# Values and sums of an attention kernel in 128x32 column tiles, queries ordered by parity

**Trace summary.** How to read it: one execution, slowest core, us unless ns; L and a number is a source line. 1 busy time by engine, 2 the same in 40 slices (tenths; PEclk the granted TensorE clock), 3 DMA queues, 4 the chain that set the end, 5 groups by cost and what they waited for, 6 DMA issues and landing times.

```text
span 2263.9 us, 48866 instructions; the slowest of 8 cores (2250.7 to 2263.9 us)
## 1 busy us (share of the span) xinstructions
PE 2119.7 (94%) x17712; PEld 1053.3 (47%) x17712; DVE 821.2 (36%) x1018; ACT 1937.8 (86%) x2050; POOL 119.3 (5%) x125
## 2 busy tenths in 40 slices
PE   3999999989798999999999999999999999999597
PEld 1455455445244545545345545455344545554243
DVE  1345344455576554121242222221343221122532
ACT  0699899989898999999999999999999999999000
POOL 0000010000010000010110000010120000010300
PEclk9999999999999999999999999999999999999799
DMA  9766665345776552243311111243211112242247
GB/s 162 169 136 127 116 160 129 97 110 122 193 185 191 167 157 98 94 127 108 99 15 41 51 52 62 90 128 116 71 25 52 43 48 71 90 136 94 56 158 251
DMA packets 117444, 248.68 MB, mean 110 GB/s; under 512 B 51424, under 2 KB 51680, under 8 KB 116192
## 3 DMA queue, kind: packets, MB, share of 16 engines
q1 hardware_dynamic: 113760, 224.59, 36.5%
q0 software_dynamic: 3456, 20.97, 4.7%
HBM read 218.26 MB, written 35.65 MB: 112 GB/s over the span
## 4 chain that ended last, share of the span: by engine, by line
PE 63%; ACT 19%; issue 6%; DMA 5%; DVE 4%; SPq 1%; ACTq 0%; POOL 0%; another core or an unknown queue 0%; DVEq 0%; POOLq 0%
PE psO L732 26%; ACT PT L765 19%; PE psF L638 16%; PE psS L706 10%; PE psS L683 5%; PE psS L708 4%; PE psF L683 2%; DMA wq<-qout 2%; DMA Wk_sb<-Wk 1%; DMA Wch<-W 1%; DMA gscr<-gacc 1%; DVE x L806 1%; DMA grow<-gscr 0%; SPq L470 0%; ACTq L764 0%
## 5 line engine op out<-in xcount | busy, mean ns | idle before, releaser
L765 ACT ACTIVATE PT<-psS 128x1024 bf16<-128x1024 f32 x2048 | 1936.3, 1036 | 159.2 <-PE psS L708 138.5
L732 PE MATMUL psO<-PT,V 64*128 64x512 bf16 x8192 | 1319.4, 377 | 13.1 <-DVE o_sb L896 11.7
L706 PE MATMUL psS<-Q,K 64*128 64x512 bf16 x2048 | 769.2, 376 | 40.6 <-ACT PT L765 18.3
L708 PE MATMUL psS<-Q,K 64*128 64x512 bf16 x2048 | 778.3, 380 | 0.0
L732 PEld LDWEIGHTS psO<-PT,V 64*128 64x128 bf16 x8192 | 498.9, 94 | 379.8 <-issue 138.2
L706 PEld LDWEIGHTS psS<-Q,K 64*128 64x128 bf16 x2048 | 190.5, 93 | 460.5 <-issue 413.3
L638 PE MATMUL psF<-x1T,ring 64*128 64x512 bf16 x1536 | 303.7, 377 | 5.9 <-DVE hT L809 5.0
L638 PE MATMUL psF<-ring,hT 64*128 64x512 bf16 x1536 | 277.7, 376 | 1.0 <-DVE hT L809 1.0
L903 DVE RECIPROCAL rec<-o_sb 64x128 f32<-64x128 f32 x256 | 215.5, 903 | 4.5
L708 PEld LDWEIGHTS psS<-Q,K 64*128 64x128 bf16 x2048 | 190.7, 93 | 38.5 <-issue 1.4
L809 DVE TENSOR_SCALAR hT<-psF,b1c 128x512 bf16<-128x512 f32 x106 | 74.7, 746 | 336.8 <-PE psF L638 326.6
(11 more groups left out here) (69 smaller groups left out, 803.0 us busy)
## 6 DMA issues: line engine op xcount, KB each, us to landing
ring<-wq SPq DMA_DIRECT2D x192, 512.0 KB, 3.4
Wch<-W SPq DMA_DIRECT2D x128, 512.0 KB, 6.3
wq<-qout SPq DMA_DIRECT2D x64, 256.0 KB, 5.3
Q<-qs SPq DMA_DIRECT2D x64, 128.0 KB, 4.5
x<-x POOLq DMA_DIRECT2D x16, 512.0 KB, 10.6
y<-x SPq DMA_DIRECT2D x16, 512.0 KB, 3.7
xT<-xT POOLq DMA_DIRECT2D x4, 1024.0 KB, 36.2
qs<-stg SPq DMA_DIRECT2D x32, 128.0 KB, 3.5
```

The lines of the kernel that those rows point to most:

```text
L706: e.matmul(psS[:, at:at + 512], K[0:64, g * 128:g * 128 + 128], Q[0:64, q:q + 512], start=True, stop=True, tile_position=(0, 0))
L708: e.matmul(psS[:, at + 512:at + 1024], K[64:128, g * 128:g * 128 + 128], Q[64:128, q:q + 512], start=True, stop=True, tile_position=(64, 0 ...
L732: return e.matmul(psO[:, half * 512:half * 512 + 512], V[lo:lo + 64, v:v + 128], PT[lo:lo + 64, at:at + 512], start=(g == 0 and side == 0 ...
L765: e.activation(PT[:, (s % PTR) * 1024:(s % PTR) * 1024 + 1024], psS[:, (s % 2) * 1024:(s % 2) * 1024 + 1024], AF.Exp, scale=SOFT_SCALE).th ...
```

**Starting point.**

| | before |
|---|---|
| timed executions | 2485.1 and 2501.98 us, median 2493.54 |
| profiled execution | 2265.49 us, its span 2263.9 us |
| spans of the 8 cores in it | 2250.7 to 2263.9 us |
| granted TensorE clock of the cores in it | 0.984 to 0.987 |
| PE busy | 2119.7 us, 94%, 17712 matmuls |
| PEld (weight loads) busy | 1053.3 us, 47% |
| ACT busy | 1937.8 us, 86% |
| DVE busy | 821.2 us, 36% |
| POOL busy | 119.3 us, 5% |
| chain of waits that ended last | PE 63%, ACT 19%, issue 6%, DMA 5%, DVE 4% |

**Task.**

```python
scale = 1.0 / sqrt(D)                                  # D = 1024
Q = (x @ Wq + bq) * scale; K = (x @ Wk + bk) * scale; V = x @ Wv + bv
Qr = transpose(Q.reshape(B * H, dk, L), (0, 2, 1))     # dk = 64, L = 8192
Kr = K.reshape(B * H, dk, L)
w = softmax(Qr @ Kr)
Vr = transpose(V.reshape(B * H, dv, L), (0, 2, 1))
a = (w @ Vr).reshape(B, L, D) @ Wo + bo
x = layernorm(x + a)
h = relu(x @ quantize(W1).T + b1)
x = layernorm(x + h @ quantize(W2).T + b2)
```

**Change tried.** Values and sums get matmuls of their own. The values of a key group are eight matmuls of 128 rows and 32 columns, and the sums four, with a 128x32 tile of ones; each of the four column tiles (at partition 0, 32, 64 and 96) is one matmul of a set of four. A key group's values and sums are issued in one piece, in the odd step, where before they were two units, one per step. In psO the two query halves lie one above the other (partitions 0 to 63 and 64 to 127), in one bank; psU, another bank, holds the sums of each quarter. VectorE copies both, swaps neighbouring quarters of the sums, adds them, inverts in four pieces and writes the tile with one multiplication. So that this one multiplication writes A2, the columns of Wq and bq are ordered by parity on the host. V has half its former size, and comes with one DMA where it took two.

```diff
-RECS = 8
+RECS = 4
+NORMS = RECS + 3
 def value_units(s):
...
-        if r < 7:
-            out += [(p, 0, r - 5), (p, 1, r - 5)]
-        else:
-            g, second = (r - 3) // 2, (r - 3) % 2
-            out.append((p, g, (g + 1 + second) % 2))
+        if r in (5, 6):
+            out.append((p, r - 5))
+        elif 7 <= r <= STEPS + 1 and r % 2 == 1:
+            out.append((p, (r - 3) // 2))
...
-                top = 0 if r in (5, 6) else 3 if r in (3, 4) else 2
+                top = 0 if r in (5, 6) else 3 if r in (3, 4) else 1 if r % 2 else 2
...
-            def values(p, g, side):
+            def values(p, g):
...
-                if side != side_now[0]:
-                    e.wait_ge(pV, done_units[0])
-                    side_now[0] = side
-
-                def one(half, odd, upper):
-                    lo = 64 * upper
-                    v = ((2 * m + odd) * 8 + fb) * 128
+                def weights(half, odd):
                     at = ((2 * g + half) % PTR) * 1024 + odd * 512
-                    return e.matmul(psO[:, half * 512:half * 512 + 512],
-                                    V[lo:lo + 64, v:v + 128], PT[lo:lo + 64, at:at + 512], start=(g == 0 and side == 0 and odd == 0),
-                                    stop=(g == 31 and side == 1 and odd == 1), tile_position=(lo, 0))
+                    return PT[:, at:at + 512]
 
                 for odd in range(2):
-                    one(0, odd, side)
-                    last = one(1, odd, 1 - side)
+                    v = fb * 512 + (2 * m + odd) * 64
+                    for half in range(2):
+                        for part in range(2):
+                            at = 64 * half + 32 * part
+                            e.matmul(psO[at:at + 32, :], V[:, v + 32 * part:v + 32 * part + 32], weights(half, odd),
+                                     start=(g == 0 and odd == 0), stop=(g == 31 and odd == 1),
+                                     tile_position=(0, at))
+                for half in range(2):
+                    for odd in range(2):
+                        at = 64 * half + 32 * odd
+                        last = e.matmul(psU[at:at + 32, :], ones[:, :], weights(half, odd),
+                                        start=(g == 0), stop=(g == 31), tile_position=(0, at))
                 last.then_inc(pV, 1)
...
+                e.tensor_copy(o_sb[:, :], psO[:, :])
+                e.tensor_copy(u_sb[:, :], psU[:, :]).then_inc(vO, 1)
+
+            def swap_quarters(p):
+
+                e.wait_ge(vO, p + 1)
+                for q in range(4):
+                    a, b = 32 * q, 32 * (q ^ 1)
+                    e.tensor_copy(t_sb[a:a + 32, :], u_sb[b:b + 32, :]).then_inc(vSwap, 1)
+
+            def add_quarters(p):
+
+                e.wait_ge(vSwap, 4 * (p + 1))
+                e.tensor_tensor(u_sb[:, :], u_sb[:, :], t_sb[:, :], ALU.add).then_inc(vSum, 1)
 
             def invert(p, k):
...
-                e.reciprocal(rec[:, c:c + 1024 // RECS], o_sb[64:128, c:c + 1024 // RECS]).then_inc(vRec, 1)
-
-            def divide(p, par):
-
-                if par == 0:
-                    e.wait_ge(vRec, RECS * (p + 1))
-                e.tensor_tensor(AP(A2, par * 64 * 4096 + (p % NP) * 64, [[4096, 64], [512, 8], [1, 64]]),
-                                AP(o_sb, par, [[1024, 64], [2, 8], [16, 64]]),
-                                AP(rec, par, [[1024, 64], [2, 8], [16, 64]]), ALU.mult).then_inc(vMul, 1)
+                e.wait_ge(vSum, p + 1)
+                c = k * (512 // RECS)
+                e.reciprocal(rec[:, c:c + 512 // RECS], u_sb[:, c:c + 512 // RECS]).then_inc(vRec, 1)
+
+            def divide(p):
+
+                e.wait_ge(vRec, RECS * (p + 1))
+                e.tensor_tensor(AP(A2, (p % NP) * 64, [[4096, 128], [512, 8], [1, 64]]),
+                                o_sb[:, :], rec[:, :], ALU.mult).then_inc(vMul, 1)
...
+    def parted(w):
+
+        return f32(w).reshape(-1, 64, 8, 2).transpose(0, 3, 2, 1).reshape(-1, 1024)
```

More of the change, by code:

```diff
@@ L61, in value_units @@
         r = s - STEPS * p
-        if not (0 <= p < NB * NP and 5 <= r <= STEPS + 2):
+        if not 0 <= p < NB * NP:
             continue
-        if r < 7:
-            out += [(p, 0, r - 5), (p, 1, r - 5)]
-        else:
-            g, second = (r - 3) // 2, (r - 3) % 2
-            out.append((p, g, (g + 1 + second) % 2))
+        if r in (5, 6):
+            out.append((p, r - 5))
+        elif 7 <= r <= STEPS + 1 and r % 2 == 1:
+            out.append((p, (r - 3) // 2))
     return out
 def value_count(p, g):
-    return 2 * (32 * p + g) + 2 + (g == 0)
+    return 32 * p + g + 1
 def is_switch(group, k):
@@ L145, in side_plan @@
         s = STEPS * (p + 1) + 4
-        for k in range(RECS + 2):
+        for k in range(NORMS):
             while not is_free(s, False):
@@ L162 @@
 NORM, PREP = side_plan()
-NORMED = {p: s for s, (p, k) in NORM.items() if k == RECS + 1}
+NORMED = {p: s for s, (p, k) in NORM.items() if k == NORMS - 1}
 assert all(NORMED[NP * h - 1] < HSTEPS * h + O_AT for h in range(1, NB))
@@ L228, in build_nc @@
     K = alloc("K", [128, 4096], BF16)
-    V = alloc("V", [128, 8192], BF16)
+    V = alloc("V", [128, 4096], BF16)
+    ones = alloc("ones", [128, 32], BF16)
     Q = alloc("Q", [128, QR * 1024], BF16)
     PT = alloc("PT", [128, PTR * 1024], BF16)
-    o_sb = alloc("o_sb", [128, 1024], F32)
-    rec = alloc("rec", [64, 1024], F32)
+    o_sb = alloc("o_sb", [128, 512], F32)
+    u_sb = alloc("u_sb", [128, 512], F32)
+    t_sb = alloc("t_sb", [128, 512], F32)
+    rec = alloc("rec", [128, 512], F32)
     A2 = alloc("A2", [128, 4096], BF16)
@@ L275, in build_nc @@
         psS = E(nc.psum_tensor("psS", [128, 2048], F32))
-        psO = E(nc.psum_tensor("psO", [128, 1024], F32))
+        psO = E(nc.psum_tensor("psO", [128, 512], F32))
+        psU = E(nc.psum_tensor("psU", [128, 512], F32))
         psF = E(nc.psum_tensor("psF", [128, 1024], F32))
@@ L302, in build_nc @@
         vInit, vEv, vO, vRec, vMul = sem("vInit"), sem("vEv"), sem("vO"), sem("vRec"), sem("vMul")
+        vSwap, vSum = sem("vSwap"), sem("vSum")
         vPrep, vGacc, vX1bf, vLn1, vY = sem("vPrep"), sem("vGacc"), sem("vX1bf"), sem("vLn1"), sem("vY")
@@ L442, in load_kv @@
                 e.wait_ge(pV, value_count(p, 8 * m + 7))
-                for j in (2 * m, 2 * m + 1):
-                    e.dma_start(AP(V, j * 1024, [[8192, 128], [128, 8], [1, 64]]),
-                                AP(vsh, h * 524288 + j * 64, [[4096, 128], [512, 8], [1, 64]])).then_inc(sV[m], 16)
+                e.dma_start(AP(V, m * 128, [[4096, 128], [512, 8], [1, 128]]),
+                            AP(vsh, h * 524288 + m * 128, [[4096, 128], [512, 8], [1, 128]])).then_inc(sV[m], 16)
             def load_chunk(c):
@@ L608, in group_inputs @@
                         e.wait_ge(sW["o"], 16)
-                    e.wait_ge(vMul, 2 * (NP * h + 2 * i + 2))
+                    e.wait_ge(vMul, NP * h + 2 * i + 2)
                 if kind == "f1":
@@ L709, in scores @@
                          start=True, stop=True, tile_position=(64, 0)).then_inc(pS, 1)
-            side_now, done_units = [0], [0]
-            def values(p, g, side):
+            def values(p, g):
                 h, m, fb = p // NP, g // 8, g % 8
-                if g == 0 and side == 0:
-                    if p >= 1:
-                        e.wait_ge(vO, p)
+                if g == 0 and p == 0:
+                    e.wait_ge(vInit, 2)
+                if g == 0 and p >= 1:
+                    e.wait_ge(vO, p)
@@ L720, in values @@
                 if p % NP == 0 and h >= 1 and fb == 0:
-                    e.wait_ge(sV[m], 32 * h)
+                    e.wait_ge(sV[m], 16 * h)
                 if p == NB * NP - 1 and g >= 30:
                     e.wait_ge(aExp, STEPS * p + 2 * g + 2)
-                if side != side_now[0]:
-                    e.wait_ge(pV, done_units[0])
-                    side_now[0] = side
-                def one(half, odd, upper):
-                    lo = 64 * upper
-                    v = ((2 * m + odd) * 8 + fb) * 128
+                def weights(half, odd):
@@ L739, in values @@
+                for half in range(2):
[3 more added lines that the diff above has]
+                                        start=(g == 0), stop=(g == 31), tile_position=(0, at))
                 last.then_inc(pV, 1)
-                done_units[0] += 1
             for G in range(NPRO):
@@ L749, in _ @@
                     next(fill)
-                for p, g, side in value_units(s):
-                    values(p, g, side)
+                for p, g in value_units(s):
+                    values(p, g)
             for _ in fill:
@@ L779, in _ @@
             e.memset(warm[0:1, 0:8], 0.0).then_inc(vInit, 1)
-            e.memset(AP(V, 64, [[8192, 128], [128, 64], [1, 64]]), 1.0)
+            e.memset(ones[:, :], 1.0).then_inc(vInit, 1)
             def evacuate(G):
@@ L790, in evacuate @@
```

(41 more changed lines are left out.)

**Predicted.** The prediction took TensorE, at a lower clock in the timed runs, to bound the steps: 2493 us, less 270 for saved matmul slots, plus 170 for changes of tiling, gives 2393 us, range 2290 to 2630.

**After the run.** The kernel now needs 1.6% more time.

The changed kernel takes 2304.25 us (median of 11 executions), the kernel before 2276.43 us (median of 10). The remaining eight of the changed kernel took 2301 to 2315 us, mean 2304.4, and the remaining six of the kernel before 2259 to 2284 us, mean 2268.2, like its profiled execution. Their ratio is 1.0159, 95% interval 1.0126 to 1.0193: slower by 1.6%.

The account below looks back on a forecast made before the run.

Parts of the forecast that it names:

- A slot less per group, 0.215 us: Values and sums per key tile: three slots of 32-column matmuls replace four pairs, saving 220 us at full clock.
- Two changes of tiling for 150 to 180 ns: TensorE leaving and re-entering the 64-row form per key tile was to cost 150 to 180 ns together, some 170 us.
- The strongest case against the forecast: Both tiling changes show whole tail and part of a weight load: 460 us, 2680 us; that or half way, chance 0.36.
- TensorE then bounds the steps, and what it saves counts in full: In the 2048 steps of timed runs, a lower clock makes TensorE the bound, so its whole saving, about 270 us, counts.
- The pace that the sum started from: Timed executions of 2493.5 us, with steps of about 1.1 us, were taken as the starting time before the change.
- The stretch of 400 to 700 us as a sample of a lower clock: This profile stretch, granted 0.96 with 284 exponentials of 1056 ns, was taken to show TensorE's lower clock in timed runs.
- VectorE off the path: VectorE halves its reciprocals (903 ns each), adds five small operations, and at 36% busy does not set the time.
- ScalarE as the bound under about 2200 us: ScalarE's exponentials, 1936.3 us in the steps, would hold the kernel's time above about 2200 us.
- the stretched saving: The saved slot in 1024 key tiles was raised from 220 us to about 270 us at the timed runs' pace.

**Why the prediction was wrong.**

The prediction said: 220 us of matmul streams fall away (270 at the slower pace of the timed executions), two changes of tiling per key group take some 170 us back, and TensorE bounds the steps, so 4% faster. It came out 1.6% slower, 2304 us against 2268 (means of the executions that are compared).

The main cause is the price of the changes of tiling. Before, everything in the 2048 steps (one exponential each, two steps for a group of 256 keys) ran in tiles of 64 rows. Now values and sums use 128x32 tiles between scores and fillers (projections and feed-forward layer) of 64 rows, and at each of the two borders per group of keys the next matmul starts 306 to 316 ns after the last one. Within a form that time is one slot, 215 ns. Over 1024 groups the borders cost 193 us of the 220 that were saved. The other part is waiting, as far as the starts tell: what is neither slot nor border grew by 66 us, and that turned the 27 us left into a loss of 39 (the spans of the profiled executions, 2263.9 and 2302.7 us).

Three runs bear the first part out. With the same three slots at the same place in 64-row form, so that no tiling changes, the kernel took 2194.25 us, 110 less. With the work of a group cut in two pieces, so that there are four borders in place of two, it took 2394.18 us, 90 more. With matmuls of 128x128 at the same place the borders cost the same 0.1 us each, and with their fourth slot the kernel took 2437.7 us: it is the change of form that costs, not the 32 columns. (The first and the last of these give results that are not the layer's, and each is one execution.)

Point by point:

- **A slot less per group, 0.215 us: right.** Four 128x32 matmuls ran at once, twelve in three slots, and the count of slots fell from 8496 to 7472, which is 220 us. The Trainium skill, "TensorEngine Tiling (Array Packing)", Key Properties, says that tiles work independently; the trace agrees.
- **Two changes of tiling for 150 to 180 ns: right mechanism, size a little short.** They took about 190 ns, 193 us in all against 170. The same section of the Trainium skill says that a change of mode drains the engine. The runs show a loss at every border, of 0.09 to 0.11 us each, which is less than the 0.16 us by which a matmul outlasts its slot. The strongest case against the forecast, 450 ns per group and 2680 us, did not come.
- **"TensorE then bounds the steps, and what it saves counts in full": this step failed, and with it the sign.** Of the two steps of a key group, TensorE bounds only the one that holds the values. Values and sums came in one piece of three slots and two borders, 0.84 us, in every odd step, with scores buffered only two deep. The exponential that follows such a step started 1083 ns after the one before it, and the other 935 ns, near the 921 ns at which exponentials follow back to back. Steps without values were 67 before and 1025 after; what is neither slot nor border grew there from 31 to 183 us, and fell from 168 to 83 us in the steps with values. So the saving came with waits for ScalarE, a term that the sum put at nothing; that the whole 66 us are such waits is argued from these starts. Moving the fillers out of the steps with the values gave 30 us back, 2274.04 us. What makes the rest of the 66 us was not tried apart.
- **The pace that the sum started from: wrong, 50 us.** It took the two executions timed ahead, 2493.5 us, for the kernel's usual pace, and stretched the saving from 220 to 270 us. That TensorE runs at a lower clock in such executions is borne out by one of 2509.81 us, whose cores had a granted clock of 0.84 to 0.88. But six of its ten executions took 2259 to 2284 us, and the profiled one, 2265.49 us, had a granted clock of 0.985. There steps of 963 ns (1500 to 2000 us) lie near ScalarE's 921, so less of a saving can count.
- **The stretch of 400 to 700 us as a sample of a lower clock: misread.** It held 284 exponentials, 1056 ns each, at a granted clock of 0.96, which is 4% less clock for 10% more time. In slices of 25 us, eight of the twelve ran at a clock of 1.00 with 26 to 28 exponentials; the shortfall lies in the other four, where TensorE was busy for only 17 to 20 of 25 us. One slice of each kind: its length, busy us (and instructions) of PE, PEld, DVE, ACT and POOL, then the granted clock, the DMA share and GB/s:
```profile
500.00:525.00 25.00, 24.66 (x220) 12.67 (x218) 12.89 (x15) 24.03 (x26) 0.00 (x0) 1.00 0.67 183
...
600.00:625.00 25.00, 19.37 (x129) 7.29 (x129) 18.29 (x21) 17.26 (x19) 0.00 (x0) 0.82 0.72 171
```
- **VectorE off the path: right.** Its reciprocals fell from 215.5 to 108.4 us and its busy time from 821 to 750, and its share of the chain of waits that ended last was 4% before and after.
- **ScalarE as the bound under about 2200 us: near.** With values and sums in 64-row form, and so no borders, ScalarE held 58% of the chain of waits, at 2194.25 us.

The forecast was a gain of 100 us, and the spans show a loss of 39. Of the 139 us between them, 66 are the growth of what is neither slot nor border, 50 the stretched saving and 23 the size of the borders. That 2304 us lies near the low end of the range of 2290 to 2630 us is luck: the range was built on 2493.5 us, and the same 4% off 2268 us would have been 2177 us.

**What to carry to other kernels.**

When two engines are each within a few per cent of the step, count a saving on one of them as starts per step, borders included: a matmul form that saves one slot of 0.215 us and brings two changes of tiling at 0.095 us saves nearly nothing. By these numbers such a form should pay where more than one slot is saved per visit, or where its neighbours are brought into the same form; neither was tried with a kernel that computes the layer. Keep the steps even when the buffer between the engines is two deep (30 us here), and check the pace of a kernel by the profiled execution before building a sum on a timed one that differs from it by 10%.

**What the runs showed of the hardware.**

- A change between 64x128 tiles and 128x32 or 128x128 tiles costs 91 to 107 ns beyond the slot of 215 ns (medians of the four kernels with such changes, granted clock 0.98 to 0.99 over the span), in either direction, at both widths. That is near the 92 to 98 ns that a weight load is recorded with, and at a border the load starts with its matmul in place of ahead of it; whether the load or a drain is what one pays for was not separated.
- Four matmuls of 128x32 with 512 columns each, with four streams of 128 partitions, start within about 0.01 us of one another and take one slot of 0.215 us. Eight of their weight loads show 0.12 us together, though each is recorded with 94 ns.
- The recorded length of an exponential of 128x1024 is not its pace. It is 1036 ns in the mean before and 1023 ns after the change, while back to back they start every 921 ns (the median in both kernels). In the changed kernel those that follow without a gap last 1022 ns and those after a gap 1024 ns, in the kernel before 1038 and 1024 ns; what makes the difference is not shown.
